# Graph layer on eight cores: the last three row tiles loaded in 1 MB transfers, each gated on an earlier landing

**Trace summary.** The page is one execution under the profiler, slowest core; times in us unless marked ns, Lnnn a source line. Parts: engine busy times, 40 slices in busy tenths (PEclk is TensorE's granted clock), DMA queues, the critical chain, the costliest instruction groups (busy, mean ns, idle before and its releaser), DMA issues.

```text
span 824.8 us, 2994 instructions; the slowest of 8 cores (822.8 to 824.8 us)
## 1 busy us (share of the span) xinstructions
PE 353.9 (43%) x618; PEld 153.1 (19%) x618; DVE 338.0 (41%) x478; ACT 258.9 (31%) x300; POOL 320.4 (39%) x403
## 2 busy tenths in 40 slices
PE   0253253243323513315544253525344353888646
PEld 0121121111111101102211121212111111333435
DVE  2434334332442434335444444334533444545445
ACT  1323223322332322223333333323432333534432
POOL 5553653643624264666631443144224323220000
PEclk9966766756666758666567766676767577799988
DMA  9999999999999999999999999999999999999995
GB/s 271 341 345 338 340 346 334 345 343 342 342 344 346 341 339 346 342 344 344 348 344 341 343 342 344 343 340 347 339 345 345 344 342 346 346 344 347 341 344 188
DMA packets 23204, 278.33 MB, mean 337 GB/s; under 512 B 2577, under 2 KB 2962, under 8 KB 3730
## 3 DMA queue, kind: packets, MB, share of 16 engines
q1 hardware_dynamic: 23186, 278.15, 98.6%
HBM read 277.09 MB, written 1.05 MB: 337 GB/s over the span
## 4 chain that ended last, share of the span: by engine, by line
DMA 87%; DVE 9%; POOL 2%; issue 1%; SPq 0%; PE 0%; POOLq 0%; DVEq 0%
DMA chunk<-adj_rows 87%; DVE parts L420 8%; POOL lane_sums L320 1%; POOL lane_sums L319 1%; DVE x_own L473 0%; POOL h_own L304 0%; SPq L246 0%; DVE stats L408 0%; POOL root L344 0%; SPq L235 0%; POOL rstd L277 0%; PE banks L542 0%; POOLq L84 0%; DVE newton_row L427 0%; DVE meanvar L412 0%
## 5 line engine op out<-in xcount | busy, mean ns | idle before, releaser
L483 PE MATMUL banks<-t_tiles,dh 128*128 128x512 f32 x416 | 293.3, 871 | 439.4 <-ACT dh L387 439.4
L420 DVE TENSOR_REDUCE parts<-chunk 128x1 f32<-128x2048 f32 (+2 forms) x115 | 256.4, 2229 | 381.3 <-DMA chunk<-adj_rows 381.1
L355 ACT ACTIVATE chunk<-chunk 128x2048 f32<-128x2048 f32 (+2 forms) x115 | 214.3, 1864 | 395.5 <-DMA chunk<-adj_rows 395.2
L483 PEld LDWEIGHTS banks<-t_tiles,dh 128*128 128x128 f32 x416 | 114.2, 289 | 617.3 <-issue 617.3
L344 POOL TENSOR_TENSOR root<-total,minus_half 128x1 f32<-128x1 f32 x56 | 31.0, 554 | 265.9 <-DVE total L466 265.4
L299 POOL TENSOR_SCALAR var_eps<-meanvar 128x2 f32<-128x2 f32 x32 | 7.3, 228 | 197.0 <-DVE meanvar L412 196.8
L387 ACT ACTIVATE dh<-x_ring,scale 128x256 f32<-128x256 f32 x52 | 26.4, 508 | 150.4 <-DVE scale L442 150.4
L320 POOL TENSOR_TENSOR lane_sums<-lane_sums,t_tiles 128x1024 f32<-128x1024 f32 x28 | 65.5, 2341 | 2.2
L319 POOL TENSOR_TENSOR lane_sums<-lane_sums,t_tiles 128x1024 f32<-128x1024 f32 x28 | 65.6, 2343 | 1.0 <-DMA t_tiles<-adj_cols 0.2
L304 POOL TENSOR_SCALAR x_ring<-x_ring,meanvar 128x256 f32<-128x256 f32 x56 | 63.7, 1146 | 2.9
L427 DVE TENSOR_SCALAR newton_row<-root,total 128x1 f32<-128x1 f32 x56 | 15.3, 273 | 85.2 <-POOL root L344 85.2
(11 more groups left out here) (47 smaller groups left out, 109.1 us busy)
## 6 DMA issues: line engine op xcount, KB each, us to landing
chunk<-adj_rows SPq DMA_DIRECT2D x111, 2048.0 KB, 25.5
t_tiles<-adj_cols SPq DMA_DIRECT2D x28, 1024.0 KB, 31.0
x_ring<-x_rows SPq DMA_DIRECT2D x7, 1024.0 KB, 26.7
t_own<-adj_cols SPq DMA_DIRECT2D x4, 1024.0 KB, 33.2
x_own<-x_rows SPq DMA_DIRECT2D x1, 1024.0 KB, 34.0
chunk<-adj_rows SPq DMA_DIRECT2D x1, 1024.0 KB, 19.3
out_rows<-x_own SPq DMA_DIRECT2D x3, 256.0 KB, 2.6
chunk<-adj_rows SPq DMA_DIRECT2D x1, 512.0 KB, 20.1
```

The costliest lines, as they stand in the source:

```text
L355: nc.scalar.activation(rows, rows, ACT.Copy, accum_out=part_of(tile, 2 * i + 1)).then_inc(act_summed, 1)
L420: nc.vector.tensor_reduce(part_of(tile, 2 * i), chunk_of(n)[:, 0:half], AX, ALU.add).then_inc(dve_summed, 1)
L483: last = nc.tensor.matmul(m_ps[:, IH * f + k, :], features[:, P * f:P * f + P], t_of(tile)[:, BANK * k:BANK * k + BANK], start=start, stop ...
```

**Timings so far.**

| what | value |
|---|---|
| time, median of 3 (lowest to highest) | 828.28 us (827.43 to 828.35) |
| profiled execution, span of the slowest core | 824.8 us |
| spans of the eight cores | 822.8 to 824.8 us |
| moved by the slowest core, mean rate | 278.33 MB, 337 GB/s |
| DMA share of the chain that ended last | 87% |
| PE, DVE, ACT, POOL busy | 43%, 41%, 31%, 39% |
| last `total` of core 1 (VectorE) starts at | 815.64 us |

**Task.**

```python
def gnn(x, adj, W, b):
    adj_hat = adj + jnp.eye(adj.shape[0], dtype=adj.dtype)
    d = 1.0 / jnp.sqrt(adj_hat.sum(axis=1))
    norm_adj = d[:, None] * adj_hat * d[None, :]
    h = norm_adj @ x
    return h @ W.T + b

h = jnp.maximum(_layernorm(x, axis=-1), 0.0)
x = x + gnn(h, adj, W, b)
```

**Change tried.** The last three row tiles (12 MB) are cut into 1 MB pieces, 128 x 2048, except that the very last chunk keeps its four pieces; six chunk places hold two pieces each (the last one four). Each piece has its own semaphore. SyncE waits, before it issues pieces 108 to 116, until the piece three ahead (108 and 109) or two ahead (110 to 116) has landed. Pieces 117 to 119 are issued right behind piece 116. The number of sums to wait for when a slot is used again is now counted (`summed_in`), and the parts of the row sums lie at offsets of their own per tile.

```diff
--- before.py
+++ after.py
@@ -27,14 +27,22 @@
 
 
 CHUNK = 4096
-LAST_PIECES = [(CHUNK // 2, CHUNK // 4, CHUNK * 5 // 32, CHUNK * 3 // 32)]
-WIDTHS = [[CHUNK] * (N // CHUNK)] * (FT - 1) + [[CHUNK] * (N // CHUNK - 1) + [w for s in LAST_PIECES for w in s]]
+PIECE_TILES = 3
+LAST_PIECES = [(CHUNK // 2, CHUNK // 2)] * (PIECE_TILES * N // CHUNK - 1) + [
+    (CHUNK // 2, CHUNK // 4, CHUNK * 5 // 32, CHUNK * 3 // 32)]
+WIDTHS = [[CHUNK] * (N // CHUNK)] * (FT - PIECE_TILES) + [
+    [w for s in LAST_PIECES[i:i + N // CHUNK] for w in s] for i in range(0, len(LAST_PIECES), N // CHUNK)]
 CHUNKS = [(tile, sum(w[:i]), width) for tile, w in enumerate(WIDTHS) for i, width in enumerate(w)]
 FIRST_CHUNK = [sum(map(len, WIDTHS[:tile])) for tile in range(FT + 1)]
 CHUNK_SLOTS = 4
 PIECES_AT = FIRST_CHUNK[FT] - sum(map(len, LAST_PIECES))
 PIECE_PLACES = [(PIECES_AT + s, sum(widths[:i])) for s, widths in enumerate(LAST_PIECES) for i in range(len(widths))]
-PARTS = 2 * max(map(len, WIDTHS)) + 1
+PARTS_AT = [sum(2 * len(w) + 1 for w in WIDTHS[:tile]) for tile in range(FT + 1)]
+
+
+GATED = PIECES_AT + 2
+LAST_GATED = len(CHUNKS) - len(LAST_PIECES[-1])
+GATE = {n: n - (3 if n < PIECES_AT + 4 else 2) for n in range(GATED, LAST_GATED + 1)}
 PAD = 64
 
 GROUP = OT
@@ -108,7 +116,7 @@
         var_eps = sb("var_eps", [P, TILES])
         rstd = sb("rstd", [P, TILES])
         newton = sb("newton", [P, OT])
-        parts = sb("parts", [P, (FT - 1) * (2 * len(WIDTHS[0]) + 1) + PARTS])
+        parts = sb("parts", [P, PARTS_AT[FT]])
         total = sb("total", [P, FT])
         root = sb("root", [P, FT])
         newton_row = sb("newton_row", [P, FT])
@@ -197,8 +205,16 @@
             return chunk[at % CHUNK_SLOTS][:, first:first + CHUNKS[n][2]]
 
         def part_of(tile, i, count=1):
-            at = (2 * len(WIDTHS[0]) + 1) * tile + i
+            at = PARTS_AT[tile] + i
             return parts[:, at:at + count]
+
+        def place_of(n):
+
+            return PIECE_PLACES[n - PIECES_AT][0] if n >= PIECES_AT else n
+
+        def summed_in(place):
+
+            return sum(1 for n in range(len(CHUNKS)) if place_of(n) <= place)
 
         def landed(n):
 
@@ -240,9 +256,12 @@
             for n, (tile, first, width) in enumerate(CHUNKS):
                 if n >= CHUNK_SLOTS:
 
-                    before = (PIECE_PLACES[n - PIECES_AT][0] if n >= PIECES_AT else n) - CHUNK_SLOTS
-                    sp.wait_ge(dve_summed, before + 1)
-                    sp.wait_ge(act_summed, before + 1)
+                    before = summed_in(place_of(n) - CHUNK_SLOTS)
+                    sp.wait_ge(dve_summed, before)
+                    sp.wait_ge(act_summed, before)
+                if n in GATE:
+
+                    sp.wait_ge(*landed(GATE[n]))
                 sp.dma_start(chunk_of(n), adj_rows[tile, :, first:first + width]
                              ).then_inc(landed(n)[0], 16)
 
@@ -287,8 +306,10 @@
             pool.memset(ones[:, :], 1.0)
             pool.memset(ones_row[0:1, :], 1.0)
             whole = 2 * len(WIDTHS[0]) + 1
-            pool.memset(parts[:, 0:whole * (FT - 1)].rearrange("p (t i) -> p t i", i=whole)[:, :, whole - 1], 1.0)
-            pool.memset(part_of(FT - 1, 2 * len(WIDTHS[-1])), 1.0)
+            pool.memset(parts[:, 0:whole * (FT - PIECE_TILES)].rearrange("p (t i) -> p t i", i=whole)[:, :, whole - 1],
+                        1.0)
+            for tile in range(FT - PIECE_TILES, FT):
+                pool.memset(part_of(tile, 2 * len(WIDTHS[tile])), 1.0)
             pool.memset(lane_sums[:, :], 0.0).then_inc(consts_ready, 1)
             pool.wait_ge(consts_ready, 1)
```

**Effect.** Run time stayed within half a per cent, up by 0.43%.

The changed kernel takes 831.92 us (median of 5, 831.29 to 832.31) against 827.82 us before (827.23 to 828.35), 4.1 us more. The ratio estimated from the runs is 1.0043 times before, 95% interval 1.0031 to 1.0056; the two medians alone give 1.0050. In the profiled execution the spans of the eight cores are 826.6 to 829.6 us.

What follows compares the result with a forecast made beforehand. The prediction took the last 25 us of loading to be bound by the stream of loads, at 341 GB/s on core 1. It summed 828.3 - 1.5 = 826.8 us, range 824.3 to 829.8.

Steps and rivals of the forecast that it cites:

- faster in the likeliest case: Whole kernel: faster by over 0.2%, chance 0.46; within 0.2%, 0.32; slower, 0.22.
- a gain of about 1.5 us: End of the load stream: part of an estimated 2 to 3 us of drain comes back, 1.5 us.
- 1 us of slack: At the gated loads: 1.9 us of wake, issue and landing against 3.1 us of queued 1 MB leaves about 1 us.
- the room: Last 10 MB of loads: engines ahead held to some 3 us before the slowest, so the slow ones get more bandwidth.
- The sum of the other side: Nine gated loads: round trip longer than a store's, all engines idle 0.4 us each, 831.5 us; slower had chance 0.22.
- Everything behind the last landing is unchanged: After the last load lands: nothing changes, so drain time won back lies on the path.

Runs made afterwards that it cites:

- the shorter filler: Changed kernel with 6 unread matmuls put behind TensorE's second weighting, in place of 12 in an earlier run; 829.94 us, 1.0042 times before.
- the changed kernel's second set: The changed kernel as it is, timed again on a chip where the kernel before takes 826.51 us; 830.11 us, 1.0045 times before.

**Why the prediction was wrong.**

The prediction said 826.8 us with a range up to 829.8 us, faster in the likeliest case; measured were 831.9 us.

**The main cause.** The gate that holds each 1 MB load until the second one ahead of it has landed keeps only 2 MB in the queue, and that is too little to keep the stream of loads at its full rate. With all nine waits taken out and the 1 MB loads kept, the kernel took 1.0005 times before (0.9988 to 1.0022), against 1.0043 with them. With the wait set to the third load ahead throughout, it took 1.0004 times before (0.9986 to 1.0022). On one and the same chip landings came 3.51 us apart with two ahead, 3.15 us with three ahead and 3.12 us without a gate (3.36 us with two ahead on the chip of the main result). Both parts of the loss go with the gate: in the profile after, the last piece is summed 2.2 us later and the end behind it is 12.0 us long in place of 9.7 (mean of the cores), and without the gate the end is 10.1 us long.

**What was right.** The kernel is bound by its stream, the engines drain unevenly at the end, and a gate evens them out. Between the first and the last of the 16 DMA engines to be done with a load lie 6.5 us without a gate, 2.5 us with three ahead and 1.15 us with two ahead. In the profile after, core 0 ends its stream at 337, 393, 301 and 34 GB/s in successive microseconds, where it had 235, 257, 111, 42 and 11. With windows of 1 us, the stream lost over its last seven microseconds, counted against 340 GB/s, 3.0 us before and 1.8 us after (mean of the cores). The estimate of a gain of about 1.5 us at this place was near the 1.1 us that came.

**The step that failed.** The prediction judged the depth of the queue by its slowest engine alone. It took the round trip of a load from a store of 256 KB, 2.6 us less 0.75 us for its bytes, 1.9 us of wake, issue and landing, and set that against the 3.1 us that 1 MB still in the queue lasts. It read off 1 us of slack, concluded that the slowest engine wouldn't run dry, and expected the engines behind to get the room that those ahead leave.

The round trip wasn't longer than that. On core 0 in the profile after, 0.33 us lie between the last packet of a load and its last semaphore increment, 0.08 us between that and the issue, and 1.2 us between an issue and its first packet where most engines were idle: 1.6 us. But the engines ahead of the slowest one did run dry. At the first load with two ahead about 12 of the 16 engines had stopped (mean of the cores), at the second about 9, at the later ones a few, and the first packets of engines that had stopped took about 0.7 us. And the room didn't go to the engines behind. On one chip the engines were busy for 0.96 of the time with two ahead and for 1.00 without a gate, and a packet of 8 KB took 420 ns in place of 389 ns. So less than half of the lost rate (301 GB/s in place of 334) shows as engines standing still, and the rest as longer packets, those behind a stop among them. Why the others took longer as well (411 ns in place of 390) isn't told by these runs.

The Trainium skill, page "DMA: Bandwidth & Descriptors", section "Anatomy of one DMA", puts the fixed cost of one transfer that GpSimd issues at about 2 us and most of it at the confirmation of the last byte. The loads here, issued by SyncE, come near the size with 1.6 us but not the split: 1.2 us lie ahead of the first packet.

**What was overlooked in the diff.** The gate steps from three ahead to two ahead. On core 0 one load was issued at 782.66 us and the next at 788.47 us, and the rate of 785 to 790 us was 252 GB/s at a DMA share of 0.66. Against 341 GB/s that is 1.3 us of stream in one place (89 of 341, times 5 us).

**The sum of the other side.** The prediction named the way to slower, a longer round trip with all engines idle at nine gated loads for 0.4 us each, 831.5 us (its own terms, 828.3 and nine times 0.4, make 831.9), and gave it too small a chance. That the time came out there is luck in part. A landing did come 0.39 us later with two ahead than without a gate on the same chip, but with no longer round trip and with few engines idle. The sharper end gave part of it back, the last landing was only 2.2 us later, and the rest of the loss was behind it.

**"Everything behind the last landing is unchanged" was the other wrong step.** The instructions are the same, their time is not. TensorE does its second weighting, then waits for the last load. That idle time rose from 0.8 to 3.3 us (mean of the cores), and the 16 matmuls that followed took 6.0 us in place of 3.7 us; on core 2 the granted clock was 0.50 in them (1.2 GHz). In the kernel before with the weighting alone moved ahead, so that TensorE idled 2.5 to 5.1 us at this place and no load was touched, the same matmuls took 5.3 to 6.7 us and the time rose to 1.0021 times before (1.0004 to 1.0038). "TensorE: Matmul & The Clock Gate" of the Trainium skill, in its section "What's actually happening", ascribes this to a clock gate that follows how busy TensorE has been; the rows agree that it falls after idle time. How much of the 4.1 us the clock makes is open: in the profiled executions the end behind the last landing is 2.3 of 4.5 us, but when unread matmuls filled most of the idle time of the changed kernel, the mean span of the cores fell by 1.1 us and the kernel's time by only 0.2 us, since the slowest core counts and on that core the clock fell all the same in the profiled execution.

**Where the gain of the even end went.** With three ahead the end of the stream was sharp as well (365, 199, 32 GB/s on one core), and still the kernel took what it took before. The last piece came no earlier than without a gate (827.4 against 827.3 us). The loss lies where the gates set in: 325, 300 and 317 GB/s from 790 to 805 us (mean of the cores) against 333, 334 and 344 without a gate, 1.0 us of stream. There the engines that were up to 6.5 us ahead had to wait for those behind, so it seems that the uneven drain was not removed but moved ahead; that is argued only.

**What to carry to other kernels.**

A queue that bounds the kernel must hold more than the loads that a round-trip sum says: that sum speaks for the slowest engine, and the others wait for it. Measure how far apart landings come at each depth, since one megabyte more was here the difference between 3.51 and 3.15 us per landing. A smoother end of a stream is no gain by itself; look whether the last landing moves. And when a change shifts when the last data come, look at how long TensorE idles before its last matmuls: the end behind the last landing can stretch although no instruction of it has changed.

**What the runs showed that was not expected.**

- The last 16 matmuls took 5.1 us or more, as at the lower clock, after idle times of 1.9 us (one core with the shorter filler) to 5.1 us, while the 16 took 3.69 us, the time at the full clock, after 2.75 us (one core without the gate), 3.07 us (one core with three ahead) and 3.85 us (one core of the changed kernel's second set). So the idle time alone doesn't decide it.
- The same kernel before takes 827.8 and 826.5 us (medians) in two sets of runs and 841.5 us in the set on another chip, where its times spread over 8 us in place of 1.
- The DMA share shows less than half of the loss of rate: 0.96 at 301 GB/s in the stream with two ahead, against 1.00 at 334 GB/s for the same 1 MB loads without the gate (mean of the cores, same chip, between the landings of pieces 109 and 115).
